# Two grouped-convolution layers on one core: TensorE's loop written out, and each transpose split over two row tiles of 64

## The chip, the cores and the metric

The kernel runs on one core of a Trainium2 chip. The metric is the device time of one execution in microseconds (us), lower is better. A core has a matrix engine (TensorE, in the rows PE; its weight loads are listed as PEld), a vector engine (VectorE, DVE), a scalar engine (ScalarE, ACT), GpSimd (POOL) and SyncE (SP), which here issues all transfers; 16 DMA engines carry these.

## The reference

`x` is fp32 of shape 32 x 56 x 56 x 512 (image, row, column, channel). Two layers follow each other, each:

```
h = relu(bn1(group_conv1x1(x, w1) + b1))      # 8 groups, 512 -> 128 channels
h = channel_shuffle(h, 8)
h = bn3(bn2(depthwise3x3(h, dw_w) + dw_b))    # SAME padding, 128 channels
h = bn4(group_conv1x1(h, w2) + b2)            # 8 groups, 128 -> 512 channels
x = relu(x + h)
```

## The kernel before, in words

Each image is cut into 4 units of 14 rows (784 pixels), 128 units in all, and a unit into 7 tiles of 112 pixels (two image rows), done as part 0 (4 tiles) and part 1 (3 tiles). The batch norms are folded into weights and biases in a short preparation. The work is a software pipeline over units. In step s TensorE does, with unit numbers behind the letters:

1. `mid_part(0)`, unit s-3: into PSUM banks 0 to 3, one for each 128 channels, go w2 of layer 0 (L306, four row tiles of 32), the bias (L310), and on top the residual x, by transposes of `x_sb` (L314). ScalarE copies them with relu to `mid_sb` in two pairs of banks (L426).
2. `conv1` of layer 1, unit s-4 (L292), then `out_part(0)`, unit s-6: banks 0 to 3 again, bias (L329), w2 of layer 1 (L336), and `mid_sb` by transposes (L341). ScalarE copies to `out_sb` in two pairs (L437).
3. `transposes` of part 0 of unit s (L282) into banks 4 to 7, copied to `xt_sb` by ScalarE (L396).
4. `mid_part(1)`, `transposes` of part 1, `out_part(1)`, and `conv1` of layer 0 for unit s (L292). ScalarE turns each conv1 result into `h_sb` (L406) and does the first of the nine depthwise taps (L416).

Banks 0 to 3 are thus filled four times in a step, and every fill but the first of all waits for ScalarE's two copies of the fill before (`mid_ready`, `o_ready`). VectorE does the eight other taps of each layer, 16 in a step, alternating between the two layers where both have work (L599). Its tap 6 waits for the first `h` part of the next unit. SyncE loads the next unit of x (L183), moves the depthwise results to a layout by 32 partitions (`q_sb`, L212), and stores the output (L188). x is on 112 partitions, the pixels of a tile; a transpose loads x (112 rows by 128 channels) as weights and streams a 112 x 112 identity past it. In `out_part` the weights are 128 x 112 of `mid_sb`, and the identity is 128 x 128.

Every engine's program has 8 steps written out, a hardware loop over 30 images of 4 steps each, and the last steps written out (`run_steps`). Lines of before:

```
tr = pe.transpose(ps[:, bank + k, TILE * t:TILE * (t + 1)],
                  x_sb[:, uv, first + t, P * c:P * (c + 1)], ident_sb[0:TILE, 0:TILE])
...
run_steps(pe, step, 0, IMAGES, TOTAL - 1 + LAG_OUT)
```

Of the kernel before, what the change touches and what calls it, by code (L numbers as in the profile page):

```python
# [8 lines left out]
ACT = mybir.ActivationFunctionType  # L9
# [4 lines left out]
IMAGES, H, W, C = 32, 56, 56, 512  # L14
# [3 lines left out]
P = 128  # L18
# [37 lines left out]

# [4 lines left out]
def conv_stack_kernel(nc, x, cols, w1, w2, masks, ident, out):  # L62
    x_v = x.rearrange("n (u t r) w c -> (n u) (r w) t c", u=UNITS, t=TILES)
    out_v = out.rearrange("n (u t r) w c -> (n u) (r w) t c", u=UNITS, t=TILES)

    with ExitStack() as ctx:
# [6 lines left out]
        x_sb = sb("x_sb", [TILE, UNITS, TILES, C])  # L73
        xt_sb = sb("xt_sb", [P, CHUNKS, UPIX])
# [70 lines left out]
        q_moved = [[sem(f"q{n}_moved_{slot}") for slot in range(2)] for n in range(LAYERS)]  # L145
        mid_filled = sem("mid_filled")
        mid_ready = sem("mid_ready")
        o_filled = sem("o_filled")
# [3 lines left out]
        Q_DMAS = 16 * (P // QUAD)  # L152

# [88 lines left out]
        def _(pe):  # L242
# [29 lines left out]
            def transposes(v, uv, img, part, pair, bank, free):  # L272

                if pair == 0:
                    pe.wait_ge(x_loaded[uv][part], 16 * (img + 1))
                if free is not None:
                    pe.wait_ge(*free)
                first, n = PARTS[part]
                for k in range(2):
                    c = 2 * pair + k  # L280
                    for t in range(n):
                        tr = pe.transpose(ps[:, bank + k, TILE * t:TILE * (t + 1)],  # L282
                                          x_sb[:, uv, first + t, P * c:P * (c + 1)], ident_sb[0:TILE, 0:TILE])
                tr.then_inc(t_filled, 1)

            def conv1(n, part, src, ready, free):
                pe.wait_ge(*ready)
                if free is not None:
                    pe.wait_ge(*free)
                a, b = span(part)  # L290
                for c in range(CHUNKS):
                    mm = pe.matmul(ps[QUAD * c:QUAD * (c + 1), C1_BANK[n] + part, 0:b - a], w1_sb[:, n, c, :],  # L292
                                   src[:, c, a:b], start=True, stop=True)
                mm.then_inc(c1_filled[n], 1)

            def mid_part(s, u, i, part, free):
# [15 lines left out]
                for c in range(CHUNKS):  # L312
                    for t in range(n):
                        tr = pe.matmul(ps[:, c, TILE * t:TILE * (t + 1)],  # L314
                                       x_sb[:, uw, first + t, P * c:P * (c + 1)], ident_sb[0:TILE, 0:TILE],
                                       start=False, stop=True, is_transpose=True, skip_group_check=True)
                    if c % 2 == 1:
                        tr.then_inc(mid_filled, 1)

            def out_part(s, u, i, part, free):  # L320
                uz, slot = (u - LAG_OUT) % UNITS, (u - LAG_OUT) % 2
# [16 lines left out]
                for r in range(CHUNKS):  # L338
                    for t in range(n):
                        cut = slice(TILE * (first + t), TILE * (first + t + 1))  # L340
                        tr = pe.matmul(ps[0:TILE, r, P * t:P * (t + 1)], mid_sb[:, uz, r, cut], ident_sb[:, :],  # L341
                                       start=False, stop=True, is_transpose=True, skip_group_check=True)
                    if r % 2 == 1:
                        tr.then_inc(o_filled, 1)

            def step(s, u, i):
# [11 lines left out]
                if back:  # L358
                    src = mid_sb[:, (u - LAG_C1) % UNITS, :, :]
                    conv1(1, 0, src, (mid_ready, 4 * v + 2), (xt_ready, 4 * s) if active(s, 1) else (h_ready[1], 2 * v))  # L360
                    conv1(1, 1, src, (mid_ready, 4 * v + 4), None)
# [16 lines left out]
                if here:  # L378
                    if isinstance(s, int) and s == 0:
                        prepare()  # L380
                        pe.wait_ge(bias_ready, 1)
                    conv1(0, 0, xt_sb, (xt_ready, 4 * s + 3), None)
                    conv1(0, 1, xt_sb, (xt_ready, 4 * s + 4), None)

            pe.wait_ge(params_loaded, 16 * 2)
            run_steps(pe, step, 0, IMAGES, TOTAL - 1 + LAG_OUT)

        @block.scalar
        def _(act):
            def x_pair(v, part, pair, bank):  # L390
                act.wait_ge(t_filled, 4 * v + 2 * part + pair + 1)
                if not isinstance(v, int) or v > 0:

                    act.wait_ge(c1_filled[0], 2 * (v - 1) + part + 1)
                a, b = span(part)
                nc.scalar.copy(xt_sb[:, 2 * pair:2 * pair + 2, a:b], ps[:, bank:bank + 2, 0:b - a])\  # L396
                  .then_inc(xt_ready, 1)

            def h_part(n, v, uv, part, old):
                act.wait_ge(c1_filled[n], 2 * v + part + 1)  # L400
                if old:

                    act.wait_ge(taps_done[n], LATER_TAPS * (v - 2))
                a, b = span(part)
                r0 = 1 + ROWS * uv + a // W
                nc.scalar.activation(  # L406
                    h_sb[n][:, r0:r0 + (b - a) // W, 1:1 + W],
                    ps[:, C1_BANK[n] + part, 0:b - a].rearrange("p (r w) -> p r w", w=W),
                    ACT.Relu, bias=shift_c[:, HIDDEN, BN * n:BN * n + 1]).then_inc(h_ready[n], 1)
# [268 lines left out]
```

## Time and profile before

| | |
|---|---|
| median of 3 runs | 2179.09 us (2177.63 to 2180.6) |
| the profiled execution | 2179.11 us, of which the span of its instructions 2177.3 us |
| TensorE busy | 2113.1 us (97%) |
| VectorE busy | 1976.9 us (91%) |
| ScalarE busy | 1716.3 us (79%) |
| DMA | 514.60 MB, queue q1 busy 85.6% of 16 engines' span |

Busy shares are averages over the span. What sets the pace is read from one step: which engine has no gap in it, and what ends the gaps of the others.

### The profile page before, as it was taken

Reading aid. Unit: us, or ns where it says so; the run is one execution under the profiler, and the core shown is the slowest. Engines: PE = TensorE matmul, PEld = TensorE weight load, DVE = VectorE, ACT = ScalarE, POOL = GpSimd, SP = SyncE. Lnnn points to the kernel's source line nnn. Section 1 sums busy time; section 2 is a strip of 40 time slices with the busy share of each in tenths; the row PEclk is TensorE's granted clock in tenths of the full one; section 3 lists DMA queues with packets and bytes.
Section 4 is the critical chain, followed back from the end, with each engine's and each line's share of the span. In section 5 each row is a group of like instructions: output and inputs, shape, how many; then the busy total and the mean of one; then the engine's idle time right before and its main releaser. Section 6 shows DMA issues by size and latency. Waiting matters only on the chain.

```text
span 2177.3 us, 67542 instructions
## 1 busy us (share of the span) xinstructions
PE 2113.1 (97%) x26146; PEld 1584.5 (73%) x26146; DVE 1976.9 (91%) x2135; ACT 1716.3 (79%) x2307; POOL 6.9 (0%) x9
## 2 busy tenths in 40 slices
PE   4899999999999999999999999999999999999996
PEld 2677777777777777777777777777777777777765
DVE  5899999999999999999999999999999999999993
ACT  2788888888888888888888888888888888888864
POOL 1000000000000000000000000000000000000000
PEclk7999999999999999999999999999999999999999
DMA  4589889899898898889889888889889899899854
GB/s 112 156 249 252 242 246 250 242 245 250 242 246 249 243 246 250 243 244 250 243 245 249 243 245 249 242 246 249 243 246 248 243 247 248 243 247 249 244 174 156
DMA packets 259739, 514.60 MB, mean 236 GB/s; under 512 B 25984, under 2 KB 26240, under 8 KB 259712
## 3 DMA queue, kind: packets, MB, share of 16 engines
q1 hardware_dynamic: 259712, 514.22, 85.6%
q8 instruction: 19, 0.31, 0.1%
q14 instruction: 8, 0.07, 0.0%
HBM read 205.84 MB, written 205.52 MB: 189 GB/s over the span
## 4 chain that ended last, share of the span: by engine, by line
PE 94%; DVE 2%; ACT 1%; DMA 1%; SPq 1%; issue 0%; ACTq 0%; DVEq 0%
PE ps L341 19%; PE ps L314 17%; PE ps L292 17%; PE ps L282 15%; PE ps L306 10%; PE ps L336 9%; PE ps L329 5%; PE ps L310 2%; DVE acc_sb L599 1%; DMA q_sb<-acc_sb 1%; ACT out_sb L437 1%; SPq L212 1%; DMA x_sb<-x 0%; ACT mid_sb L426 0%; PE ps L269 0%
## 5 line engine op out<-in xcount | busy, mean ns | idle before, releaser
L599 DVE SCALAR_TENSOR_TENSOR acc_sb<-h_sb,taps_sb,acc_sb 128x784 f32<-128x784 f32 x2048 | 1952.6, 1028 | 154.3 <-ACT h_sb L406 147.1
L437 ACT ACTIVATE out_sb<-ps 112x1024 f32<-112x1024 f32 (+1 forms) x512 | 441.5, 914 | 233.5 <-PE ps L341 233.5
L426 ACT ACTIVATE mid_sb<-ps 128x896 f32<-128x896 f32 (+1 forms) x512 | 394.2, 822 | 137.0 <-PE ps L314 137.0
L341 PE MATMUL ps<-ident_sb,mid_sb 128*112 128x128 f32 x3584 | 447.9, 277 | 0.0
L314 PEld LDWEIGHTS ps<-ident_sb,x_sb 112*128 112x128 f32 x3584 | 347.3, 142 | 104.2 <-issue 104.2
L341 PEld LDWEIGHTS ps<-ident_sb,mid_sb 128*112 128x112 f32 x3584 | 385.3, 134 | 33.7 <-issue 0.2
L314 PE MATMUL ps<-ident_sb,x_sb 112*128 112x112 f32 x3584 | 401.1, 264 | 0.0
L396 ACT COPY xt_sb<-ps 128x896 f32<-128x896 f32 (+1 forms) x512 | 392.8, 829 | 9.6 <-PE ps L282 9.2
L282 PE MATMUL ps<-ident_sb,x_sb 112*128 112x112 f32 x3584 | 388.1, 260 | 10.6 <-DMA x_sb<-x 8.4
L282 PEld LDWEIGHTS ps<-ident_sb,x_sb 112*128 112x128 f32 x3584 | 358.7, 142 | 14.4 <-issue 12.7
L406 ACT ACTIVATE h_sb<-ps,shift_c 128x448 f32<-128x448 f32 (+1 forms) x512 | 273.8, 586 | 53.4 <-PE ps L292 34.3
L416 ACT ACTIVATE acc_sb<-h_sb,taps_sb 128x784 f32<-128x784 f32 x256 | 243.7, 952 | 22.4 <-DMA q_sb<-acc_sb 3.9
L306 PE MATMUL ps<-q_sb,w_sb 32*128 32x448 f32 (+1 forms) x2048 | 241.7, 541 | 10.0 <-ACT out_sb L437 5.5
L336 PE MATMUL ps<-w_sb,q_sb 32*112 32x128 f32 x7168 | 240.0, 268 | 0.0
L336 PEld LDWEIGHTS ps<-w_sb,q_sb 32*112 32x112 f32 x7168 | 233.1, 172 | 6.7
L292 PE MATMUL ps<-xt_sb,w_sb 128*32 128x448 f32 (+1 forms) x2048 | 196.4, 501 | 9.4 <-DVE out_sb L586 8.3
L292 PE MATMUL ps<-mid_sb,w_sb 128*32 128x448 f32 (+1 forms) x2048 | 195.1, 499 | 0.0
L310 PE MATMUL ps<-ones_rows,bias_rows 32*128 32x448 f32 (+1 forms) x1024 | 168.3, 639 | 0.0
L306 PEld LDWEIGHTS ps<-q_sb,w_sb 32*128 32x128 f32 x2048 | 80.2, 183 | 97.7 <-ACT out_sb L437 36.9
L329 PE MATMUL ps<-bias_wide,ones_rows 32*112 32x512 f32 (+1 forms) x1024 | 119.3, 454 | 14.9 <-DMA q_sb<-acc_sb 8.9
L292 PEld LDWEIGHTS ps<-xt_sb,w_sb 128*32 128x32 f32 x2048 | 53.4, 109 | 97.2 <-issue 82.5
L329 PEld LDWEIGHTS ps<-bias_wide,ones_rows 32*112 32x112 f32 x1024 | 45.6, 168 | 102.5 <-ACT mid_sb L426 52.3
(61 smaller groups left out, 160.5 us busy)
## 6 DMA issues: line engine op xcount, KB each, us to landing
x_sb<-x SPq DMA_DIRECT2D x128, 896.0 KB, 6.0
out<-out_sb SPq DMA_DIRECT2D x128, 896.0 KB, 4.9
q_sb<-acc_sb SPq DMA_DIRECT2D x1024, 98.0 KB, 4.5
x_sb<-x SPq DMA_DIRECT2D x128, 672.0 KB, 5.7
out<-out_sb SPq DMA_DIRECT2D x128, 672.0 KB, 4.0
out_sb<-w SPq DMA_DIRECT2D x1, 128.0 KB, 5.7
ident_sb<-ident SPq DMA_DIRECT2D x1, 64.0 KB, 2.5
out_sb<-w SPq DMA_DIRECT2D x4, 16.0 KB, 4.3
```

What stands on the lines that cost most here:

```text
L282: tr = pe.transpose(ps[:, bank + k, TILE * t:TILE * (t + 1)], x_sb[:, uv, first + t, P * c:P * (c + 1)], ident_sb[0:TILE, 0:TILE])
L292: mm = pe.matmul(ps[QUAD * c:QUAD * (c + 1), C1_BANK[n] + part, 0:b - a], w1_sb[:, n, c, :], src[:, c, a:b], start=True, stop=True)
L306: pe.matmul(ps[:, r, 0:b - a], w2_sb[rows, 0, :], q_sb[0][rows, slot, a:b], start=True, stop=False, skip_group_check=True)
L314: tr = pe.matmul(ps[:, c, TILE * t:TILE * (t + 1)], x_sb[:, uw, first + t, P * c:P * (c + 1)], ident_sb[0:TILE, 0:TILE], start=False, stop ...
L329: pe.matmul(ps[0:TILE, r, 0:P * n], ones_rows[rows, 0:TILE], bias_wide[rows, 0:n, :].rearrange("p t c -> p (t c)"), start=True, stop=False ...
L336: pe.matmul(ps[0:TILE, r, P * t:P * (t + 1)], q_sb[1][rows, slot, cut], w2_sb[rows, 1, :], start=False, stop=False, skip_group_check=True)
L341: tr = pe.matmul(ps[0:TILE, r, P * t:P * (t + 1)], mid_sb[:, uz, r, cut], ident_sb[:, :], start=False, stop=True, is_transpose=True, skip_ ...
L396: nc.scalar.copy(xt_sb[:, 2 * pair:2 * pair + 2, a:b], ps[:, bank:bank + 2, 0:b - a])\
L406: nc.scalar.activation(h_sb[n][:, r0:r0 + (b - a) // W, 1:1 + W], ps[:, C1_BANK[n] + part, 0:b - a].rearrange("p (r w) -> p r w", w=W), AC ...
L426: nc.scalar.activation(mid_sb[:, uw, 2 * pair:2 * pair + 2, a:b], ps[:, 2 * pair:2 * pair + 2, 0:b - a], ACT.Relu).then_inc(mid_ready, 1)
L437: nc.scalar.activation(dst.rearrange("p t (r c) -> p r t c", c=P), src, ACT.Relu).then_inc(o_ready, 1)
L599: nc.vector.scalar_tensor_tensor(out=total, in0=window, scalar=taps_sb[:, n, k:k + 1], in1=total, op0=ALU.mult, op1=ALU.add).then_inc(taps ...
```

## The change

Four things change.

- x lies on 128 partitions instead of 112: even image rows on partitions 0 to 55, odd rows on 64 to 119. Each load of x becomes two DMAs of 56 partitions.
- Every transpose becomes two of 64 rows (56 used for x), one in each half of the array's rows, with an identity of 56 x 56 or 64 x 64. `xt_sb` now holds even and odd rows apart, so conv1 of layer 0 has two equal parts of 392 columns, and waits for the last copy of x.
- In `mid_part` and `out_part` the two row tiles write to different banks at a time (`CROSSED`), and then change over. Before they change over TensorE waits for its own first two groups (`mid_half`, `o_half`). The first pair of banks is handed to ScalarE after the third of four groups, before it was after the second.
- TensorE's 134 steps are written out, with no loop. The other engines keep theirs.

```
+CROSSED = ((0, 1), (2, 3), (1, 0), (3, 2))
+HALF = P // 2
-        x_sb = sb("x_sb", [TILE, UNITS, TILES, C])
-        xt_sb = sb("xt_sb", [P, CHUNKS, UPIX])
+        x_sb = sb("x_sb", [P, UNITS, TILES, C])
+        xt_sb = sb("xt_sb", [P, CHUNKS, 2, TILES * W])
...
-                sp.dma_start(x_sb[:, u, t:t + n, :], x_v[v][:, t:t + n, :]).then_inc(x_loaded[u][part], 16)
+                for r in range(2):
+                    sp.dma_start(x_sb[HALF * r:HALF * r + W, u, t:t + n, :], x_v[v][r][:, t:t + n, :])\
+                      .then_inc(x_loaded[u][part], 16)
...
-                        tr = pe.transpose(ps[:, bank + k, TILE * t:TILE * (t + 1)],
-                                          x_sb[:, uv, first + t, P * c:P * (c + 1)], ident_sb[0:TILE, 0:TILE])
+                        for r in range(2):
+                            rows = slice(HALF * r, HALF * r + W)
+                            tr = pe.transpose(ps[:, bank + r, W * (n * k + t):W * (n * k + t + 1)],
+                                              x_sb[rows, uv, first + t, P * c:P * (c + 1)], ident_sb[rows, rows])
...
-                for c in range(CHUNKS):
+                for k, cs in enumerate(CROSSED):
+                    if k >= 2:
+                        pe.wait_ge(mid_half, 4 * w + 2 * part + k - 1)
                     for t in range(n):
-                        tr = pe.matmul(ps[:, c, TILE * t:TILE * (t + 1)],
-                                       x_sb[:, uw, first + t, P * c:P * (c + 1)], ident_sb[0:TILE, 0:TILE],
-                                       start=False, stop=True, is_transpose=True, skip_group_check=True)
-                    if c % 2 == 1:
-                        tr.then_inc(mid_filled, 1)
+                        for r, c in enumerate(cs):
+                            rows = slice(HALF * r, HALF * r + W)
+                            tr = pe.matmul(ps[:, c, TILE * t + W * r:TILE * t + W * (r + 1)],
+                                           x_sb[rows, uw, first + t, P * c:P * (c + 1)], ident_sb[rows, rows],
+                                           start=False, stop=True, is_transpose=True, skip_group_check=True)
+                    tr.then_inc(mid_half if k < 2 else mid_filled, 1)
...
-                    conv1(0, 0, xt_sb, (xt_ready, 4 * s + 3), None)
-                    conv1(0, 1, xt_sb, (xt_ready, 4 * s + 4), None)
+                    for part in range(2):
+                        conv1(0, part, xt_sb[:, :, part, :], (xt_ready, 4 * s + 4), None)
...
-            run_steps(pe, step, 0, IMAGES, TOTAL - 1 + LAG_OUT)
+            for s in range(TOTAL + LAG_OUT):
+                step(s, s % UNITS, s // UNITS)
...
-                    act.wait_ge(c1_filled[0], 2 * (v - 1) + part + 1)
+                    act.wait_ge(c1_filled[0], 2 * v)
```

`out_part` changes as `mid_part` does, with `o_half`, and h0 rows are written every second row.

## Rows read from the trace of the kernel before

**Rows 1.** The page: DMA queues with packets and MB, issues with landing time.

```profile
q1 hardware_dynamic: 259712, 514.22, 85.6%
q8 instruction: 19, 0.31, 0.1%
...
HBM read 205.84 MB, written 205.52 MB: 189 GB/s over the span
...
q_sb<-acc_sb SPq DMA_DIRECT2D x1024, 98.0 KB, 4.5
```

**Rows 2.** Busy time by stretch: us, engines, granted clock, DMA share, GB/s.

```profile
400.00:2000.00 1600.00, 1600.00 (x19984) 1203.91 (x19976) 1491.45 (x1569) 1309.76 (x1763) 0.00 (x0) 1.00 0.89 246
...
2125.00:2151.00 26.00, 19.13 (x268) 14.29 (x260) 18.24 (x18) 14.05 (x18) 0.00 (x0) 1.00 0.52 165
```

**Rows 3.** TensorE, ScalarE and SyncE in one step: start, us, line, count.

```profile
1003.58 0.18 PEld L329 LDWEIGHTS ps<-bias_wide,ones_rows 32*112 32x112 f32 x4 [0.55 <-ACT mid_sb L426]
...
1003.90 1.05 PE L336 MATMUL ps<-w_sb,q_sb 32*112 32x128 f32 x32
...
1004.88 1.72 PEld L341 LDWEIGHTS ps<-ident_sb,mid_sb 128*112 128x112 f32 x16
...
1006.00 1.94 ACT L437 ACTIVATE out_sb<-ps 112x1024 f32<-112x1024 f32 x2 [0.72 <-PE ps L341]
...
1008.30 0.31 PEld L306 LDWEIGHTS ps<-q_sb,w_sb 32*128 32x128 f32 x8
...
1009.23 1.16 PEld L314 LDWEIGHTS ps<-ident_sb,x_sb 112*128 112x128 f32 x12 [0.33 <-issue]
...
1010.44 1.31 PE L282 MATMUL ps<-ident_sb,x_sb 112*128 112x112 f32 x12
...
1011.28 2.41 SPq L212 DMA_DIRECT2D q_sb<-acc_sb  x4
...
1011.68 0.18 PEld L329 LDWEIGHTS ps<-bias_wide,ones_rows 32*112 32x112 f32 x4
...
1012.71 1.28 PEld L341 LDWEIGHTS ps<-ident_sb,mid_sb 128*112 128x112 f32 x12
...
1015.61 0.31 PEld L306 LDWEIGHTS ps<-q_sb,w_sb 32*128 32x128 f32 x8 [0.55 <-issue]
...
1016.78 1.35 PEld L314 LDWEIGHTS ps<-ident_sb,x_sb 112*128 112x128 f32 x14 [0.48 <-issue]
```

**Rows 4.** VectorE's own timeline over four steps.

```profile
1015.94 15.22 DVE L599 SCALAR_TENSOR_TENSOR acc_sb<-h_sb,taps_sb,acc_sb 128x784 f32<-128x784 f32 x16 [1.54 <-ACT h_sb L406]
1032.27 15.23 DVE L599 SCALAR_TENSOR_TENSOR acc_sb<-h_sb,taps_sb,acc_sb 128x784 f32<-128x784 f32 x16 [1.11 <-ACT h_sb L406]
```

**Rows 5.** Waits, 130 to 2110 us: total, times, longest.

```profile
ACT out_sb L437 <- PE ps L341: 204.4, 243, 2.0
...
DVE acc_sb L599 <- ACT h_sb L406: 133.1, 120, 1.5
```

**Rows 6.** Groups by line, form kept apart: count, busy, mean ns.

```profile
L341 PEld LDWEIGHTS ps<-ident_sb,mid_sb 128*112 128x112 f32 x3584 | 385.3, 134 | 33.7 <-issue 0.2
L282 PEld LDWEIGHTS ps<-ident_sb,x_sb 112*128 112x128 f32 x3584 | 358.7, 142 | 14.4 <-issue 12.7
...
L292 PEld LDWEIGHTS ps<-mid_sb,w_sb 128*32 128x32 f32 x2048 | 53.4, 109 | 80.8 <-issue 31.9 <-ACT mid_sb L426 31.2
...
L245 PEld LDWEIGHTS ps<-cols_sb,out_sb 128*128 128x128 f32 x2 | 0.3, 191 | 0.0
```

**Rows 7.** The preparation on TensorE: matmuls with 128 weight columns.

```profile
12.86 0.38 PE L245 MATMUL ps<-cols_sb,out_sb 128*128 128x108 f32 x2
...
13.08 0.39 PE L246 MATMUL ps<-cols_sb,out_sb 128*128 128x108 f32 x2
...
30.52 0.54 PEld L264 LDWEIGHTS ps<-beta_sb,w_sb 32*128 32x128 f32 x16 [3.40 <-DVE out_sb L560]
```

**Rows 8.** VectorE in the ramp, and its last taps.

```profile
93.01 37.92 DVE L599 SCALAR_TENSOR_TENSOR acc_sb<-h_sb,taps_sb,acc_sb 128x784 f32<-128x784 f32 x40 [0.46 <-ACT h_sb L406]
```

More of the change, by code:

```diff
@@ L274, in transposes @@
                 if pair == 0:
-                    pe.wait_ge(x_loaded[uv][part], 16 * (img + 1))
+                    pe.wait_ge(x_loaded[uv][part], X_DMAS * (img + 1))
                 if free is not None:
@@ L289, in conv1 @@
                     pe.wait_ge(*free)
-                a, b = span(part)
                 for c in range(CHUNKS):
-                    mm = pe.matmul(ps[QUAD * c:QUAD * (c + 1), C1_BANK[n] + part, 0:b - a], w1_sb[:, n, c, :],
-                                   src[:, c, a:b], start=True, stop=True)
+                    mm = pe.matmul(ps[QUAD * c:QUAD * (c + 1), C1_BANK[n] + part, 0:src.shape[-1]], w1_sb[:, n, c, :],
+                                   src[:, c, :], start=True, stop=True)
                 mm.then_inc(c1_filled[n], 1)
@@ L337, in out_part @@
                                   start=False, stop=False, skip_group_check=True)
-                for r in range(CHUNKS):
+                for k, cs in enumerate(CROSSED):
+                    if k >= 2:
+                        pe.wait_ge(o_half, 4 * z + 2 * part + k - 1)
                     for t in range(n):
                         cut = slice(TILE * (first + t), TILE * (first + t + 1))
[L341 to L344, printed above, removed]
+                        for h, c in enumerate(cs):
+                            rows = slice(HALF * h, HALF * (h + 1))
+                            tr = pe.matmul(ps[0:TILE, c, P * t + HALF * h:P * t + HALF * (h + 1)],
+                                           mid_sb[rows, uz, c, cut], ident_sb[rows, rows],
+                                           start=False, stop=True, is_transpose=True, skip_group_check=True)
+                    tr.then_inc(o_half if k < 2 else o_filled, 1)
             def step(s, u, i):
@@ L392, in x_pair @@
                 if not isinstance(v, int) or v > 0:
-                    act.wait_ge(c1_filled[0], 2 * (v - 1) + part + 1)
-                a, b = span(part)
-                nc.scalar.copy(xt_sb[:, 2 * pair:2 * pair + 2, a:b], ps[:, bank:bank + 2, 0:b - a])\
+                    act.wait_ge(c1_filled[0], 2 * v)
+                first, n = PARTS[part]
+                dst = xt_sb[:, 2 * pair:2 * pair + 2, :, W * first:W * (first + n)]
+                nc.scalar.copy(dst.rearrange("p k r x -> p r k x"),
+                               ps[:, bank:bank + 2, 0:2 * n * W].rearrange("p r (k x) -> p r k x", k=2))\
                   .then_inc(xt_ready, 1)
@@ L403, in h_part @@
                     act.wait_ge(taps_done[n], LATER_TAPS * (v - 2))
[L404 to L409, printed above, removed]
+                if n == 0:
+                    rows, size = slice(1 + ROWS * uv + part, 1 + ROWS * (uv + 1), 2), TILES * W
+                else:
+                    a, b = span(part)
+                    rows, size = slice(1 + ROWS * uv + a // W, 1 + ROWS * uv + b // W), b - a
+                nc.scalar.activation(h_sb[n][:, rows, 1:1 + W],
+                                     ps[:, C1_BANK[n] + part, 0:size].rearrange("p (r w) -> p r w", w=W), ACT.Relu,
+                                     bias=shift_c[:, HIDDEN, BN * n:BN * n + 1]).then_inc(h_ready[n], 1)
             def tap0(n, y, uy, halves):
```

13 lines of the change are left out of this document (9 added, 4 removed).

## The prediction

> **What bounds the kernel now.** I read the busy time by stretch first, then one step on the timeline, then the waits. In the steady stretch TensorE is busy in all 1600 us, VectorE in 1491 and ScalarE in 1310, the clock is at its upper level, 2.4 GHz, throughout, and the DMA engines are 89% busy [rows 2]. A step is 16.33 us: VectorE's groups of 16 taps begin that far apart [rows 4]. TensorE has no wait of weight there; ScalarE waits for TensorE's transposes (204.4 us for L341 alone) and VectorE waits 133.1 us for the h that follows from TensorE [rows 5]. So TensorE sets the step, and its transposes stand in it 84 times.
>
> Second in line is VectorE: 16 taps take 15.22 us as a group, whose last tap is shown at its full 1.03 us; between starts lie (15.22 - 1.03) / 15 = 0.946 us, so an unbroken step is 15.14 us [rows 4]. It has run so: 40 taps in a row in the ramp [rows 8]. ScalarE needs 1309.8 / 98 = 13.4 us a step [rows 2].
>
> **What a transpose costs, by row.** Twelve of L282 take 1.31 us, the last shown with 0.26: (1.31 - 0.26) / 11 = 95.5 ns each, for 112 moving columns. Of L341 the loads of 16 span 1.72 us, those of 12 span 1.28: 0.44 / 4 = 110 ns each, for 128 moving columns [rows 3]. The cost goes up with the moving columns (0.85 ns each) though L341 has fewer weight columns, 112 against 128. So the weight load is hidden, and it is the stream that is paid. How long is a load? A record has a fixed part: outside transposes 191 ns with 128 columns against 109 with 32 is 0.85 ns a column and 82 fixed. In transposes 142 ns with 128 and 134 with 112 columns is 0.5 a column [rows 6]; with 82 fixed, 60 ns for 128. I take 56 ns for either kind of half-transpose: x has 56 moving columns (48 ns) under a load of 53 to 60, `mid_sb` 64 moving columns (54 ns) under a shorter load.
>
> Do two row tiles run side by side? Four do: 32 matmuls of L336 with 128 columns take 1.05 us, 25 to 29 ns each, thus some 108 for four, where one alone would need 110 [rows 3]. Their loads do too: 16 loads of 128 columns in L264 with a single moving column take 0.54 us [rows 7], (0.54 - 0.18) / 15 = 24 ns each. So one old transpose, now a pair, goes from 95.5 to 56 ns for x and from 110 to 56 for `mid_sb`. Bounds: 48 ns (stream only) and 112 (tiles taking turns).
>
> **The sum for TensorE.** 56 transposes of x a step save 40 ns, 28 of `mid_sb` 54: 3.7 us. The new wait at the change-over stands before group 3. Groups 1 and 2 take 8 x 56 = 0.45 us with four tiles, and group 1 is complete 0.17 (last start) + 0.21 (a 64-column matmul's length, 0.26 less the columns saved) + 0.05 after its start: a stop of about 0.05; with three tiles about 0.10. Behind it stand only TensorE's own next groups. Four such stops are 0.3. 16.33 - 3.7 + 0.3 = 12.9 us of TensorE's own work. It is no longer the bound.
>
> **The hand-over through banks 0 to 3.** A fill can't start before ScalarE has emptied the last one, so the four fills with their copies make a chain. Before it runs 4.31, 4.72, 3.38 and 3.93 us, L306 or L329 to the next (999.28, one step before 1015.61; 1003.58, 1008.30, 1011.68, 1015.61) [rows 3]. After: biases and w2 as now, 1.17, 1.30, 0.93, 1.03; then three groups until ScalarE may begin, with start, stop and latency 0.96 with four tiles and 0.85 with three (3 x 4 x 56 or 3 x 3 x 56, plus 0.3); then two copies, 1.73, 1.94, 1.35, 1.51 (0.87 and 0.97 each, the parts in the ratio of their columns); then 0.05. Sum 14.8 us. The other copies and conv1 fit between. Each ns in a pair's cost adds 3 x (4 + 4 + 3 + 3) = 42 ns, so the chain passes VectorE's 15.14 from 64 ns a pair on.
>
> **The rest.** Writing the loop out I cost at nothing: TensorE has no idle time in 1600 us and some 24 rounds of the loop [rows 2], so the loop has no gap to give back. What it may cost, the fetch of the code, is priced below; TensorE's new slack of 2 us lies over its own stalls. conv1 of layer 0 now waits for the last copy of x; out_part(1) lies between, 1.5 us of transposes alone, so nothing. Its 392 + 392 columns are 448 + 336. SyncE issues 14 DMAs a step in place of 12, ahead of the moves of q in its queue. q lands after 4.5 us [rows 1]; that for L329 is issued at 1011.28 and wanted a step after 1003.58, at 1019.91, 8.6 us later [rows 3], so landings up to 4 us later cost nothing, and x itself has a step's time.
>
> **Result.** VectorE becomes the bound, 15.14 us a step. From the end of its unbroken run, 131 us, to the tail at 2115 lie 121.5 steps; each gives back 16.33 - 15.14 = 1.19: 145 us. The tail's waits may give 3 more, and near-ties with the chain and the DMA take some 5 back. The profiled execution took 2179.1 us, as the median, so 2179 - 145 + 2 = 2036 us.
>
> **Rivals.**
>
> *DMA decides (0.23).* 0.89 x 16.33 = 14.5 us of all 16 engines a step [rows 2], and x is 205.84 of 514.22 MB [rows 1]. If 56 partitions can't be dealt evenly over 16 engines, 14 of them carry x: 14.5 x (0.6 + 0.4 x 16 / 14) = 15.4 us. The code adds to it: 19 packets for the code as it is now, 0.1% [rows 1], with 18 steps' worth of TensorE's program; 134 steps with 1.4 times as many instructions make about ten times this, 1% of all engines. Step 15.3 to 15.9, time 2055 to 2125. Against it: packets are paid in full only while others crowd them, and the share of 0.89 is measured in a crowd. The Trainium skill ("DMA: Bandwidth & Descriptors", Why a DMA increments its semaphore by 16) says that the number of engines is the largest up to 16 that divides the slowest dimension of both sides, which for 56 is 14; no row of before has such a DMA.
>
> *The hand-over decides (0.15).* A pair costs 65 to 80 ns or stops are longer: 15.2 to 15.9 a step, 2040 to 2125.
>
> *The weight load isn't hidden (0.05).* In fp32 matmuls outside transposes 128 weight columns set the pace: L245 and L246 start two matmuls each 0.22 us apart, 110 ns each, with 108 moving columns [rows 7]. If half-transposes behave so, x pairs cost 110 and `mid_sb` 96: +0.8 and -0.4 us on TensorE, 16.7 to 17.0 a step, 2225 to 2265. The 142 ns records speak against it, and 95.5 ns for a transpose with 128 weight columns excludes a load of 110 there. The Trainium skill ("TensorE: Matmul & The Clock Gate", LDWEIGHTS) gives columns / 1.2 ns for any row count, 107 ns for 128, which is this rival; for transposes of one tile the trace disagrees (95.5), for the other fp32 matmuls it agrees.
>
> *Row tiles take turns in transposes (0.05), slower.* Then a pair is 2 x 56 = 112 ns: 56 x 16.5 + 28 x 2 ns = +1.0 us, with the stops 1.3: 17.6 x 121.5 steps, +155 us, about 2330. It decides from some 97 ns a pair on. For it: no transposes in row tiles are in the trace. Against it: loads and streams of four tiles overlap in every fp32 matmul of L336.
>
> *The clock falls (0.02)* as TensorE idles 2 us a step. At 74% busy it stayed at 2.4 GHz for 26 us in the tail [rows 2].
>
> **The numbers.** Forecast as above 0.50. Its own range is 2026 to 2056. Range for 8 in 10: 2026 to 2112, which leaves out the slow rivals and the worst of the DMA. This kernel tells 0.2% from no change, some 4 us. Slower 0.13 (the last three rivals, and 0.01 for one DMA engine that fetches all the code beside its x), same 0.02 (from the DMA too), faster 0.85.
>
> **What would show it.** Pairs 56 ns apart; VectorE without waits in the middle, 15.14 us a step; ScalarE's waits for L314 and L341 smaller; TensorE waiting for ScalarE at L306 and L329; the DMA share at 0.96 or more. Wrong if VectorE still waits for h: then the spacing of the pairs, or DMAs as releasers of L306, L329 or L282, tell which rival it is.

## The result: 2167 us, and where the forecast 143 us went

The changed kernel took 2167.44 us (median of 5 runs, 2161.52 to 2199.89), the kernel before 2180.6 us (5 runs beside it). The ratio is 0.993, with a 95% interval of 0.991 to 0.9949: faster by 0.7%, some 15 us, where I had forecast 143. The time lies outside the range of 2026 to 2112. The profiled execution was a disturbed one of 2199.89 us, so where a sum is made below I use the trace of the run e7 (2162.89 us), in which the same work ran.

The page of the changed kernel, cut to what answers to [rows 1]:

```profile
PE 1842.2 (84%) x36898; PEld 1300.3 (59%) x36898; DVE 1975.8 (90%) x2135; ACT 1699.7 (77%) x2307; POOL 6.8 (0%) x9
...
PEclk9898999999989999999999999999998999999976
DMA  5689999999989898999999899999998999999844
...
q1 hardware_dynamic: 262784, 514.23, 87.5%
q8 instruction: 291, 4.77, 1.0%
...
q_sb<-acc_sb SPq DMA_DIRECT2D x1024, 98.0 KB, 5.0
```

TensorE is busy 84% and not 97%, and VectorE, which should have become the bound, 90%: no engine is full. Queue q8, which brings instructions, moved 4.77 MB where it had moved 0.31, and the clock line has eights in it. The waits of the whole run (engine, line, releaser: us in total, times, longest):

```profile
ACT out_sb L467 <- PE ps L362: 241.8, 256, 7.8
DVE acc_sb L629 <- ACT h_sb L437: 160.3, 76, 10.2
...
PEld ps L331 <- issue: 136.5, 275, 2.5
PEld ps L318 <- ACT out_sb L467: 126.9, 125, 2.0
...
PEld ps L345 <- DMA q_sb<-acc_sb: 114.0, 93, 5.3
```

VectorE still waits for h, 160.3 us in 76 waits. My prediction named this as the sign of a failure. Yet the step that I forecast exists. Here is one, on the timeline (start, us, line, count, idle before):

```profile
999.49 18.05 DVE L629 SCALAR_TENSOR_TENSOR acc_sb<-h_sb,taps_sb,acc_sb 128x784 f32<-128x784 f32 x19
...
1000.75 1.02 PEld L362 LDWEIGHTS ps<-ident_sb,mid_sb 64*112 64x112 f32 x32
...
1001.81 1.94 ACT L467 ACTIVATE out_sb<-ps 112x1024 f32<-112x1024 f32 x2 [0.47 <-PE ps L362]
...
1003.80 0.31 PEld L318 LDWEIGHTS ps<-q_sb,w_sb 32*128 32x128 f32 x8 [1.04 <-ACT out_sb L467]
...
1005.62 1.35 ACT L456 ACTIVATE mid_sb<-ps 128x672 f32<-128x672 f32 x2 [0.26 <-PE ps L331]
...
1007.03 0.18 PEld L345 LDWEIGHTS ps<-bias_wide,ones_rows 32*112 32x112 f32 x4 [0.64 <-ACT mid_sb L456]
...
1011.73 1.09 PEld L331 LDWEIGHTS ps<-ident_sb,x_sb 56*128 56x128 f32 x32 [0.47 <-issue]
...
1014.66 0.21 PEld L345 LDWEIGHTS ps<-bias_wide,ones_rows 32*112 32x112 f32 x4 [0.88 <-DMA q_sb<-acc_sb]
...
1016.00 1.02 PEld L362 LDWEIGHTS ps<-ident_sb,mid_sb 64*112 64x112 f32 x32
```

From one L362 to the next are 15.25 us (forecast 15.14), VectorE runs 19 taps without a gap, and TensorE waits for ScalarE's copies at L318 and L345, as predicted; at the second L345 it waits for q too. L331 of 32 halves takes 1.09 us, where 16 whole transposes took 16 x 95.5 ns. The median step of the trace of e7 is 15.19 us, the mean 16.10: the mean is spoilt by steps that look different. This is what stands in such a one:

```profile
328.16 0.27 PEld L331 LDWEIGHTS ps<-ident_sb,x_sb 56*128 56x128 f32 x6 [0.34 <-issue]
...
330.86 0.72 PEld L331 LDWEIGHTS ps<-ident_sb,x_sb 56*128 56x128 f32 x18 [2.44 <-issue]
...
331.48 1.35 ACT L456 ACTIVATE mid_sb<-ps 128x672 f32<-128x672 f32 x2 [2.70 <-PE ps L331]
```

TensorE stops for 2.44 us in the middle of a group of transposes. No semaphore stands there: six have run, eighteen are to come, and the releaser is "issue". Around the stop, by stretch (columns as in [rows 2]):

```profile
326.00:328.00 2.00, 1.18 (x26) 0.79 (x22) 2.00 (x3) 2.00 (x4) 0.00 (x0) 1.00 0.99 203
328.00:330.00 2.00, 0.55 (x14) 0.27 (x6) 2.00 (x3) 0.78 (x1) 0.00 (x0) 1.00 1.00 283
330.00:335.00 5.00, 4.14 (x74) 3.77 (x76) 4.50 (x5) 2.59 (x4) 0.00 (x0) 0.66 0.60 202
335.00:342.00 7.00, 6.64 (x112) 3.68 (x116) 4.22 (x5) 5.77 (x9) 0.00 (x0) 1.00 0.83 222
```

Between 150 and 2000 us the profiled run has 30 gaps over 1.2 us in TensorE's matmuls, 55 us together, and 160 us at the lower clock. In the trace of e7 it is 21 gaps, 33 us together, and 130 us at the lower clock. Before had none of either.

I could now state a theory. TensorE's written-out program comes in blocks over the same DMA engines as the data. Split transposes are short, so TensorE uses its instructions up in bursts, and a block that is late stops it. Then the clock falls. The rivals are those of the prediction: the DMAs of 56 partitions crowd the engines, so that q and blocks are late; or the layout of x costs something else.

### The profile page after: what moved, and what is told of

The parts are those of the page before. It is cut to its first block, busy times and chain, and to the rows that moved or that the text cites. A ratio compares the mean times of both kernels' runs of the same rounds, so it can differ in the third digit from the quotient of the medians.

```text
span 2198.0 us, 88955 instructions
## 1 busy us (share of the span) xinstructions
PE 1842.2 (84%) x36898; PEld 1300.3 (59%) x36898; DVE 1975.8 (90%) x2135; ACT 1699.7 (77%) x2307; POOL 6.8 (0%) x9
## 3 DMA queue, kind: packets, MB, share of 16 engines
q8 instruction: 291, 4.77, 1.0%
## 4 chain that ended last, share of the span: by engine, by line
PE 49%; issue 14%; DMA 13%; ACT 12%; SPq 7%; DVE 3%; ACTq 1%; DVEq 0%
DMA q_sb<-acc_sb 13%; PE ps L362 9%; PE ps L331 9%; PE ps L318 8%; PE ps L352 8%; ACT out_sb L467 6%; PE ps L304 6%; ACT mid_sb L456 5%; PE ps L345 5%; SPq L223 4%; SPq L193 3%; DVE acc_sb L629 2%; PE ps L295 2%; PE ps L322 2%; ACTq L416 0%
## 5 line engine op out<-in xcount | busy, mean ns | idle before, releaser
L629 DVE SCALAR_TENSOR_TENSOR acc_sb<-h_sb,taps_sb,acc_sb 128x784 f32<-128x784 f32 x2048 | 1950.5, 1028 | 171.6 <-ACT h_sb L437 160.3
L456 ACT ACTIVATE mid_sb<-ps 128x896 f32<-128x896 f32 (+1 forms) x512 | 394.7, 822 | 158.2 <-PE ps L331 158.2
L318 PE MATMUL ps<-q_sb,w_sb 32*128 32x448 f32 (+1 forms) x2048 | 251.1, 548 | 137.4 <-ACT out_sb L467 113.3
L331 PEld LDWEIGHTS ps<-ident_sb,x_sb 56*128 56x128 f32 x7168 | 263.5, 141 | 137.2 <-issue 136.5
L331 PE MATMUL ps<-ident_sb,x_sb 56*128 56x56 f32 x7168 | 300.7, 232 | 27.9 <-issue 27.7
L437 ACT ACTIVATE h_sb<-ps,shift_c 128x392 f32<-128x392 f32 (+2 forms) x512 | 277.9, 599 | 49.3 <-PE ps L304 48.8
L295 PE MATMUL ps<-ident_sb,x_sb 56*128 56x56 f32 x7168 | 281.0, 229 | 28.0 <-issue 12.6
L362 PE MATMUL ps<-ident_sb,mid_sb 64*112 64x64 f32 x7168 | 292.9, 233 | 0.7 <-issue 0.6
L295 PEld LDWEIGHTS ps<-ident_sb,x_sb 56*128 56x128 f32 x7168 | 257.2, 144 | 34.7 <-issue 30.9
L362 PEld LDWEIGHTS ps<-ident_sb,mid_sb 64*112 64x112 f32 x7168 | 252.4, 138 | 42.0 <-issue 9.9
L352 PE MATMUL ps<-w_sb,q_sb 32*112 32x128 f32 x7168 | 266.9, 286 | 0.1
L352 PEld LDWEIGHTS ps<-w_sb,q_sb 32*112 32x112 f32 x7168 | 262.5, 188 | 5.3 <-issue 0.5
L318 PEld LDWEIGHTS ps<-q_sb,w_sb 32*128 32x128 f32 x2048 | 86.1, 185 | 245.0 <-ACT out_sb L467 126.9
L345 PE MATMUL ps<-bias_wide,ones_rows 32*112 32x512 f32 (+1 forms) x1024 | 127.6, 483 | 122.3 <-ACT mid_sb L456 67.6
L304 PE MATMUL ps<-xt_sb,w_sb 128*32 128x392 f32 x2048 | 209.0, 529 | 15.2 <-DVE out_sb L616 8.3
L322 PE MATMUL ps<-ones_rows,bias_rows 32*128 32x448 f32 (+1 forms) x1024 | 178.5, 647 | 4.5 <-issue 4.5
L345 PEld LDWEIGHTS ps<-bias_wide,ones_rows 32*112 32x112 f32 x1024 | 50.8, 179 | 214.4 <-DMA q_sb<-acc_sb 114.0
```

What stands on the lines that cost most here:

```text
L295: tr = pe.transpose(ps[:, bank + r, W * (n * k + t):W * (n * k + t + 1)], x_sb[rows, uv, first + t, P * c:P * (c + 1)], ident_sb[rows, rows])
L318: pe.matmul(ps[:, r, 0:b - a], w2_sb[rows, 0, :], q_sb[0][rows, slot, a:b], start=True, stop=False, skip_group_check=True)
L331: tr = pe.matmul(ps[:, c, TILE * t + W * r:TILE * t + W * (r + 1)], x_sb[rows, uw, first + t, P * c:P * (c + 1)], ident_sb[rows, rows], st ...
L345: pe.matmul(ps[0:TILE, r, 0:P * n], ones_rows[rows, 0:TILE], bias_wide[rows, 0:n, :].rearrange("p t c -> p (t c)"), start=True, stop=False ...
L352: pe.matmul(ps[0:TILE, r, P * t:P * (t + 1)], q_sb[1][rows, slot, cut], w2_sb[rows, 1, :], start=False, stop=False, skip_group_check=True)
L362: tr = pe.matmul(ps[0:TILE, c, P * t + HALF * h:P * t + HALF * (h + 1)], mid_sb[rows, uz, c, cut], ident_sb[rows, rows], start=False, stop ...
```

## The experiments

Each run has its ratio to the kernel before that ran beside it (some 2180 us throughout). "Stops" are gaps over 1.2 us in TensorE's matmuls from 150 to 2000 us, "at a block's end" how many of these stand where a block of 256 instructions of TensorE ends (by a count that is explained below, at the shifted code), "half clock" the time at 1.2 GHz in that stretch, "step" the mean distance of every sixteenth tap there. The last four are counted in the one trace of each run, the time is the median of its runs.

| run | us | ratio [95%] | stops: number, us | at a block's end | half clock, us | step, us |
|---|---|---|---|---|---|---|
| before | 2180 | 1 | 0 | 0 | 0 | 16.33 |
| changed (four runs; trace of e7) | 2162 to 2170 | 0.993 [0.991, 0.9949] | 21, 33 | 18 | 130 | 16.10 |
| e7_code_shifted | 2159.99 | 0.9911 [0.989, 0.9932] | 21, 33 | 18 | 130 | 16.10 |
| e1_unroll_only | 2179.16 | 0.9996 [0.9986, 1.0005] | 0 | 0 | 0 | 16.33 |
| e3_two_loads | 2186.52 | 1.0033 [1.0023, 1.0043] | 0 | 0 | 0 | 16.33 |
| e4_few_stores | 2121.71 | 0.9733 [0.9706, 0.976] | 15, 28 | 15 | 96 | 15.79 |
| e2b_split_looped | 2527.46 | 1.1625 [1.1579, 1.1671] | 56, 207 | in a loop | 434 | 19.03 |
| e5_out_only_looped | 2322.64 | 1.0659 [1.0635, 1.0684] | 26, 134 | in a loop | 147 | 17.53 |
| e6_out_only_unrolled | 2117.01 | 0.971 [0.9692, 0.9729] | 1, 1 | 0 | 0 | 15.75 |
| e8_code_shifted_64 | 2149.22 | 0.9856 [0.9819, 0.9893] | 19, 32 | 12 | 72 | 15.92 |
| e9_x_only | 2145.74 | 0.9828 [0.9803, 0.9852] | 9, 14 | 8 | 31 | 16.06 |
| e11_mid_out | 2079.50 | 0.9528 [0.9511, 0.9545] | 12, 21 | 1 | 10 | 15.48 |
| e12_all_on_112 | 2107.39 | 0.9679 [0.9655, 0.9703] | 11, 19 | 3 | 24 | 15.60 |
| e13_112_two_loads | 2151.19 | 0.986 [0.9791, 0.9929] | 13, 21 | 12 | 116 | 16.06 |

### The loop written out, alone

```
-            run_steps(pe, step, 0, IMAGES, TOTAL - 1 + LAG_OUT)
+            for s in range(TOTAL + LAG_OUT):
+                step(s, s % UNITS, s // UNITS)
```

> The kernel before with only TensorE's loop written out. Theory A (code): written-out code comes in blocks of 16 KB over the same busy DMA engines, and a late block stops TensorE for about 2 us; in this kernel TensorE sets the pace, so each stop costs its full length: some 200 blocks, 10 to 30 of them late, 2195 to 2240 us. Theory B (data: moves of q land late because x goes over 14 engines): nothing changes, 2176 to 2184 us. Theory C (the hand-over of banks 0 to 3): nothing changes.

Page and windows of this run:

```profile
q8 instruction: 207, 3.39, 0.7%
```
```profile
400.00:2000.00 1600.00, 1600.00 (x19991) 1204.18 (x19984) 1491.38 (x1568) 1310.72 (x1764) 0.00 (x0) 1.00 0.90 247
```

207 blocks come in, and TensorE is busy in all 1600 us, as in [rows 2]. In the old program no block stops TensorE. Written-out code alone costs nothing here, and Theory A, which had 10 to 30 late blocks in this run, missed. Its densest stretch, L329 to L282 with 136 loads and matmuls, takes the 4.7 us from 1003.58 to 1008.30 [rows 3]; in the changed kernel the same stretch from L345 on has 200 in some 3.4 us.

### x in two DMAs of 56 partitions, alone

```
-                sp.dma_start(x_sb[:, u, t:t + n, :], x_v[v][:, t:t + n, :]).then_inc(x_loaded[u][part], 16)
+                for r in range(2):
+                    rows = slice(W * r, W * (r + 1))
+                    sp.dma_start(x_sb[rows, u, t:t + n, :], x_v[v][rows, t:t + n, :]).then_inc(x_loaded[u][part], 16)
```

> The kernel before with each load of x as two DMAs of 56 partitions, nothing else. Theory A: 2176 to 2184 us. Theory B: the two DMAs keep fewer engines busier, q and x land later, waits of TensorE on DMAs appear and it is slower, 2190 us or more. Either way the landing times of q_sb and out tell how much the split load crowds the engines.

```profile
q1 hardware_dynamic: 262784, 514.23, 88.1%
...
q_sb<-acc_sb SPq DMA_DIRECT2D x1024, 98.0 KB, 5.0
```

q lands after 5.0 us where it took 4.5, and q1 is busier (88.1% where it was 85.6). The steady step doesn't feel it, 16.33 us as before; some 5 of the 7 us are lost in the ramp and 2 or 3 in the last steps. While TensorE is the bound and its loop needs no code from outside (19 blocks in the whole run), the rival "DMA decides" has little to act on.

### Two of seven output tiles stored, in the changed kernel

```
-                sp.dma_start(out_v[z][:, t:t + n, :], out_sb[0:TILE, slot, t:t + n, :]).then_inc(stored[slot][part], 16)
+                sp.dma_start(out_v[z][:, t:t + 1, :], out_sb[0:TILE, slot, t:t + 1, :]).then_inc(stored[slot][part], 16)
```

One tile of each part is stored, so five tiles of seven are never written.

> The changed kernel storing only one tile of each part, so that five of seven tiles of the output stay unwritten; 29% of the DMA traffic is gone. Theories A and B: code blocks and q land in time, VectorE sets the pace at 15.14 us a step, 2030 to 2060 us. Theory C (hand-over or VectorE's own waits, not DMA): 2150 us or more.

```profile
400.00:2000.00 1600.00, 1407.03 (x29223) 1001.49 (x29222) 1541.40 (x1625) 1339.74 (x1827) 0.00 (x0) 0.98 0.78 184
```

With 29% fewer bytes (367.43 MB on q1) the DMA share falls to 0.78, the waits for q at L345 from 114.0 to 56.7 us with none over 1.2 us among the stops, and some 43 us are won. But 15 stops, all at a block's end, and 96 us at the lower clock are still there, for 18 and 130 in the trace of e7. It is not the mean load of the DMA engines alone that decides whether a block is late. Theory A had expected 2030 to 2060 us, and missed.

### The transposes split, the loop kept

The changed kernel with TensorE's loop back, and a no-operation ahead of each wait whose value is in a register:

```
+                        pe.nop(nofuse=True)
...
-            for s in range(TOTAL + LAG_OUT):
-                step(s, s % UNITS, s // UNITS)
+            run_steps(pe, step, 0, IMAGES, TOTAL - 1 + LAG_OUT)
```

> The changed kernel with TensorE's loop put back; a no-operation instruction carries each wait against a register ahead of split transposes. One round of the loop is some 2,400 instructions of TensorE, against some 1,700 in the kernel before. Theory A (late code blocks in bursts of short instructions stop TensorE): if a round is held on the chip, the page shows some 20 to 30 code packets and the time is 2035 to 2060 us; if it isn't, 200 or more packets and stops at fixed places of every round, 2110 to 2250 us. Theory D (the stops belong to the split itself, its semaphores or its DMAs): 2155 to 2175 us whatever the packets.

Then the kernel before with only `out_part`'s transposes split, the loop kept (e5) and written out (e6). The edit of `out_part` is that of the change:

```
+                for k, cs in enumerate(CROSSED):
+                    if k >= 2:
+                        pe.wait_ge(o_half, 4 * z + 2 * part + k - 1)
+                        pe.nop(nofuse=True)
...
+                        for h, c in enumerate(cs):
+                            rows = slice(HALF * h, HALF * (h + 1))
```

> The kernel before, loop kept, x on 112 partitions; only the transposes of out_part are split over two row tiles. A round of TensorE's loop is some 1,930 instructions. 28 transposes a step go from 109 to 56 ns, less two stops: 16.33 - 1.5 + 0.15 = 15.0 us of TensorE, so VectorE's 15.14 sets the step. Theory A: few code packets, no stops, no fall of the clock, 2035 to 2055 us. Theory C (hand-over to ScalarE decides): its copies start later in out_part, 15.4 to 15.8 us a step, 2065 to 2115 us. If the round isn't held on the chip: over 200 packets and 2100 us or more.

> As the run with only out_part split, but TensorE's loop written out. Theory A: some 240 code packets, and where bursts of short instructions meet the end of a block, stops of 1.3 us or more with the clock at half behind them; fewer than in the changed kernel as its bursts are shorter: 2045 to 2110 us, slower than the looped one by 5 us or more. Theory D: same as the looped one within 4 us.

Page of e2b, then page of e5, then TensorE's timeline in e5 at the end of one round:

```profile
q8 instruction: 348, 5.70, 1.0%
```
```profile
q8 instruction: 312, 5.11, 1.1%
```
```profile
1033.52 1.52 PE L295 MATMUL ps<-xt_sb,w_sb 128*32 128x448 f32 x16
1042.18 1.88 PE L309 MATMUL ps<-q_sb,w_sb 32*128 32x448 f32 x8 [7.14 <-issue]
```

The loop turns out to be decisive, and I had not seen how. A round of four steps is some 1,700 instructions before (19 blocks in the whole run, so it stays in), some 1,930 in e5 and some 2,400 in e2b, and both of these fetch their code again in every round: 312 and 348 blocks. Each round of e5 has one stop of 3.8 to 7.1 us, always 928 matmuls on, at the same instruction; e2b has two, at L319 and L296, and in some rounds a third. So what the change does to the transposes needs the loop written out: e5 against e6 is 2323 against 2117 us. The Trainium skill ("Runtime: NRT & Kernel Launch", Instruction fetch mechanics) gives TensorE room for 2048 instructions, blocks of 256, and says that a branch out of the window stalls; the blocks of 16 KB agree. That a round of 1,930 doesn't stay in is not what 2048 would suggest, and the edge lies between 1,700 and 1,930 here.

e6 itself, steady stretch and transposes of `out_part`:

```profile
400.00:2000.00 1600.00, 1572.72 (x23573) 1142.26 (x23569) 1545.99 (x1626) 1347.06 (x1829) 0.00 (x0) 1.00 0.92 257
```
```profile
1006.38 1.11 PEld L349 LDWEIGHTS ps<-ident_sb,mid_sb 64*112 64x112 f32 x32
```

The loads of the old L341 group spanned 1.72 us [rows 3], these 1.11. TensorE is 98% busy and still the bound, with a step of 15.75 us: 28 of the 84 transposes alone bring 62 us, four times what the whole change brought.

### The code shifted against the work

The first try, 128 no-operations ahead of TensorE's program, left stops at the same places and the same 291 blocks, so it seems that they took no room in the code. It tells nothing on the question, and stands here for its trace of the changed kernel's work.

```
+            for _ in range(128):
+                pe.nop(nofuse=True)
```

> The changed kernel with 128 no-operation instructions ahead of TensorE's first step, half a code block of 256. Theory A: the long stops move to other matmuls, some 64 earlier in the count than before, as the ends of the blocks do, and the time is 2140 to 2190 us. Theory D: the stops stay at the same matmuls (2629, 4660, 5802 and so on, counted from the first) and the time is that of the changed kernel.

The second puts 64 transposes of the identity there, which are real instructions:

```
+            for i in range(64):
+                pe.transpose(ps[:, 0, P * (i % 4):P * (i % 4 + 1)], ident_sb[:, :], ident_sb[:, :])
```

> The changed kernel with 64 extra transposes of the identity ahead of TensorE's first step: 128 real instructions, half a code block of 256. Theory A (a code block late): counted over all of TensorE's instructions with the extra ones, the long stops stay at the same remainder of 256 (193), so they come 64 matmuls earlier in the work than in the changed kernel; 2145 to 2185 us. Theory D (a fixed place of the work stops): the same work, remainder 65.

I counted TensorE's instructions up to each stop: matmuls, weight loads and the waits that stand as instructions of their own. In the changed kernel long stops stand at 5313, 9410, 11714, 13505, 17601 and on; 21 of the 28 gaps over 1.25 us from 200 to 2030 us leave a remainder of 193 to 195 on division by 256. With the 64 extra matmuls the long stops stand at 8385, 12993, 25793, 28097 and on; 11 of 17 leave 193 or 194 again, counted with the extra instructions. A cause in the work, a wait or a bank, would have kept its place in the step. The stops moved with the code instead, so they belong to its blocks. The 13 at other remainders all stand at L345, where q is waited for.

So there are two kinds of stop, and the table counts the first apart. The records of q8 agree: over nine traces (the changed kernel's own, e7, e4, e6, e8, e9, e11, e12 and e13) 92 of the 93 stops at a block's end end 2.4 to 3.2 us after a packet of code begins, and 85 of the 93 are followed by a fall of the clock within 9 us. Of the 38 other stops 37 wait for q, and 7 are followed by a fall.

### Parts of the change, with the code written out

e9 is the changed kernel with `out_part` as before: x in two row tiles on 128 partitions, 260 matmuls a step in place of 288.

```
-                for k, cs in enumerate(CROSSED):
...
+                for r in range(CHUNKS):
...
+                        tr = pe.matmul(ps[0:TILE, r, P * t:P * (t + 1)], mid_sb[:, uz, r, cut], ident_sb[:, :],
```

> The changed kernel with out_part's transposes not split; x on 128 partitions, its transposes split, code written out. TensorE has 16.33 - 56 x 0.040 + 0.15 = 14.2 us a step, 260 matmuls instead of 288. Theory A: fewer or shorter stops than in the changed kernel, VectorE mostly sets the step: 2060 to 2150 us. Theory B (DMAs of 56 partitions land q late) adds waits of TensorE on q_sb, as in the changed kernel, and keeps it at 2120 or more.

e9 takes 2145.74 us, 20 us less than the changed kernel, with 9 stops for 21 and 31 us at the lower clock for 130. So with 28 fewer pairs 8 late blocks are left of 18. Its step of 16.06 us is nonetheless that of the changed kernel: VectorE waits for h 126 times, 117.0 us together, and q is waited for at L345 in 106.8 us. The trace tells why: the median step, without a stop, is itself 15.70 us. From fill to fill of banks 0 to 3 it is 4.11, 4.45, 3.23 and 3.93 us in the median, and three of the four begin within 0.11 us of ScalarE's last copy; the unsplit transposes of `out_part` make the chain longer, and behind `out_part(1)` TensorE's own work adds 0.49 us, as it did before.

e11 splits the transposes of `mid_part` and `out_part` alone and leaves x on 112 partitions, with one DMA a part. The row tiles of x are then 64 and 48 rows.

```
+                            rows = slice(HALF * r, min(HALF * (r + 1), TILE))
+                            tr = pe.matmul(ps[:, c, TILE * t + rows.start:TILE * t + rows.stop],
+                                           x_sb[rows, uw, first + t, P * c:P * (c + 1)], ident_sb[rows, rows],
```

> Transposes of mid_part and out_part split, those of x into xt_sb not; x stays on 112 partitions (row tiles of 64 and 48), loads as before, code written out: 260 matmuls a step. The run with out_part alone split took 15.70 us a step; 28 more pairs save 1.1 us, less stops of 0.15: 14.75, so VectorE's 15.14 sets the step, 2040 to 2060 us. Theory A: as e9_x_only it has as many instructions a step, so stops appear if they come from code alone: 2060 to 2120. Theory B: nothing of it here, as no DMA has 56 partitions: faster than e9_x_only by 5 us or more.

e12 is e11 with the transposes ahead of conv1 split in the same way, so all of the change but the layout and the loads of x:

```
+                for turn in range(2):
+                    if turn:
+                        pe.wait_ge(t_half, 4 * v + 2 * part + pair + 1)
...
+                        for r in range(2):
+                            k = (r + turn) % 2
```

> All transposes split, as in the changed kernel, but with x left on 112 partitions and loaded by one DMA a part; the x transposes cross banks with a stop of their own between. As many matmuls as the changed kernel, 288 a step. Theory A (code): the same stops, time within 25 us of the changed kernel, 2140 to 2170 us. Theory B (DMAs of 56 partitions): the waits for q_sb vanish and it is 2040 to 2100 us. Both at work: 2110 to 2140 us.

e13 is e12 with the two DMAs of 56 partitions, the edit of e3.

> The run with all transposes split and x on 112 partitions (2107 us), with one thing more: each load of x as two DMAs of 56 partitions, rows 0 to 55 and 56 to 111, as the changed kernel loads. The order of x in SBUF, the copies and all of TensorE's program stay. Theory B: of the 55 us by which the changed kernel (2162 us in its undisturbed runs) is slower than that run, most are the two DMAs, which land q later (4.4 to 5.0 us) and delay the blocks of TensorE's code: 2140 to 2170 us, with 20 to 30 stops of TensorE over 1.2 us between 150 and 2000 us where that run had 11. Rival E: they are the other parts of the layout (conv1 behind the last copy of a tile pair, halves of 392 columns, copies that read two partition ranges): then this run stays at 2097 to 2117 us with 9 to 14 stops.

The steady stretch of e11, and its queues:

```profile
400.00:2000.00 1600.00, 1526.35 (x26936) 1091.83 (x26930) 1572.63 (x1657) 1364.98 (x1864) 0.00 (x0) 1.00 0.92 260
```
```profile
q1 hardware_dynamic: 259712, 514.22, 86.7%
q8 instruction: 262, 4.29, 1.0%
...
q_sb<-acc_sb SPq DMA_DIRECT2D x1024, 98.0 KB, 4.5
```
```profile
PEld ps L336 <- DMA q_sb<-acc_sb: 137.4, 120, 5.3
```

e11 is the fastest of all, 2079.5 us. Its mean step, 15.48 us, is 0.34 above VectorE's floor of 15.14. Only one of its 12 stops is a late block, and ten wait for q. In all it waits for q longer than the changed kernel, 137.4 us for 114.0, though q lands after 4.5 us as before: these waits don't come from the DMAs of 56 partitions. The time is in the range of Theory A, but not for its reason: e9 has as many instructions, and 8 late blocks to this one.

The ten waits for q over 1.2 us in e11, and the eight in e12, all end 2.3 to 3.3 us after a packet of code begins; of the 229 other fills with the bias of `out_part` in that stretch 44 and 35 do. So a packet of code seems to delay q as well. No run separates that.

The same rows of e12 and of e13, first e12:

```profile
400.00:2000.00 1600.00, 1480.00 (x29622) 1021.71 (x29618) 1562.22 (x1647) 1356.66 (x1852) 0.00 (x0) 1.00 0.91 260
```
```profile
DVE acc_sb L617 <- ACT h_sb L424: 64.6, 46, 9.6
```
```profile
q_sb<-acc_sb SPq DMA_DIRECT2D x1024, 98.0 KB, 4.4
```

and e13:

```profile
400.00:2000.00 1600.00, 1471.33 (x28688) 1015.24 (x28692) 1513.71 (x1595) 1317.93 (x1795) 0.00 (x0) 0.97 0.93 252
```
```profile
DVE acc_sb L619 <- ACT h_sb L426: 118.8, 69, 8.8
```
```profile
q_sb<-acc_sb SPq DMA_DIRECT2D x1024, 98.0 KB, 4.7
```

The time of e13 is what the theory of crowding expected, 2140 to 2170 us: the two DMAs cost 44 us here. The rest of the layout would be some 14 (2151 to about 2165), which is hardly more than the spread of e13's own runs, 2134 to 2163. In e3 the same edit had cost 7. Rival E is out as the main cause. The number of stops is not the expected 20 to 30, it is 13 against 11. But they are of another kind: in e12 three stand at a block's end and eight wait for q, in e13 twelve of 13 stand at a block's end. So, with this program on TensorE and by one trace of each, the two DMAs of 56 partitions are what makes most blocks late, and they do it at nearly the same load (DMA share 0.93 for 0.91; e4 has 15 late blocks with two such DMAs a part at 0.78). Whether they would do so with whole transposes in written-out code was not run.

The clock goes with the kind of stop. All twelve late blocks of e13 are followed by a fall within 9 us, and all three of e12, but none of e12's eight waits for q. At the lower clock e13 spends 116 us, e12 24. At half the speed the 92 us more are worth up to 46 us, if TensorE is what others wait for, and VectorE's waits for h rose by 54. Why a wait for q of the same length leaves the clock alone stays open. The two were timed on the same chip but not in turns with each other; each had its own runs of before beside it, 2180.83 and 2178.48 us.

e12 itself, 2107.39 us, lies just under the range for "both at work", and the waits for q did not vanish as Theory B had it: 128.7 us. Against e11 it shows that splitting the other 28 transposes of x costs 28 us where it should relieve TensorE. The trace shows that it doesn't relieve it: between the two halves of each pair of banks the loads now start 0.34 us apart where pairs start 0.06 apart, as the wait at the change-over stands directly behind the group that it waits for. From first to last load these transposes take 1.49 + 1.24 us a step, where the whole ones of e11 took 1.40 + 1.02. The split also adds 28 blocks of code (290 against 262), 3 late ones for 1. Which of these makes the 28 us I didn't separate.

## Why the prediction was wrong

**What held.** The bound before, and the two next in line. The cost of a pair: in the trace of e7 pairs of `mid_sb` start 56 ns apart in the median, as predicted, and pairs of x 62, not 56. The 6 ns on 56 pairs are 0.34 us a step on TensorE and 0.13 on the chain: where I had put a load of 53 to 60 over a stream of 48, it seems to be the load of 128 columns that decides, and its upper value was the better one. Row tiles run side by side (both loads within 4 ns). The change-overs cost 0.05 us in `out_part` and 0.02 in `mid_part` with four tiles, 0.11 and 0.08 with three, for 0.05 and 0.10 predicted. A step without a stop takes some 15.2 us, and VectorE then runs nearly without a gap. The rivals on the weight load and on tiles taking turns are excluded.

**The step that failed** is in "The rest": "TensorE's new slack of 2 us lies over its own stalls". I had priced the code by its bytes, 1% of the DMA engines, and that is what q8 shows (291 packets, 1.0%). The price lies in when a block comes. A stop of 1.3 to 3.2 us in the middle of one fill isn't covered by slack spread over a step. The fills with their copies make a chain that I had at 14.8 us, and VectorE needs 15.14, so what TensorE loses inside a fill ScalarE gets late (2.70 us idle at L456 in the rows above), and then h is late. I computed the chain and the slack, and didn't put the one against the other.

**The chain was mis-sized too.** In the trace of e7 it is in the median 4.14, 4.34, 3.23 and 3.52 us from fill to fill, 15.23 in all where I had 14.8. The copies are as predicted; from the start of a fill to the first copy it takes 2.29, 2.35, 1.82 and 1.89 us where I had 2.13, 2.26, 1.78 and 1.88, and two of the four next fills begin 0.11 us after the last copy, not 0.05. So the chain had no slack at all beside VectorE, and the rival "the hand-over decides" is right of the steps without a stop (15.2 us), though not for its reasons: pairs cost 56 and 62 ns. It explains some 0.1 of the 0.96 us a step that are missing.

**The clock** was the rival at 0.02, argued from 26 us at 74% in the tail. There TensorE idled in short pieces. After late blocks it fell in 23 of 24 cases in the profiled run, and there are 30 falls in all, of 3.4 to 10.2 us each. By the trace of e7 the steady steps miss 117 us of the forecast (16.10 - 15.14 = 0.96 us a step, times 122). The 130 us at the lower level may make up to 65 of them, the late blocks some 30. These overlap, and I have no run that takes the clock alone away. The wait for q adds some 27 (next paragraph), the longer chain 11. Beside the 117, the ramp became 6 us longer than before (up to tap 128) and the last steps 5 (behind tap 1920), where I had forecast 3 less in all.

**The DMA rival** had a right cause and the wrong price. DMAs of 56 partitions do crowd the engines (q later by 0.5 us in e3, 0.3 in e13), and e13 shows what this does: blocks late, 44 us. What I had said of q itself, that it may be 4 us late at no cost, fails as well, but not by these DMAs. L345 waits for q 93 times in the changed kernel, up to 5.3 us, 114 us together, and e11 and e12 without such DMAs wait 137.4 and 128.7. Presumably with a step of 15.2 us and TensorE ahead of its copies the need comes earlier. What counts of these waits is what lasts beyond ScalarE's copy: the fill at L345 begins 0.11 us after it in the median and 0.33 in the mean of e7, some 0.2 us a step; in e11 the mean is 0.31. The Trainium skill ("DMA: Bandwidth & Descriptors", Why a DMA increments its semaphore by 16) predicts 14 engines for 56 partitions; the direction agrees, the number of engines isn't in the rows shown here. The rival's range, 2055 to 2125, still was too low, since it knew no stops.

**Writing the loop out "at nothing"** was right of the old program (e1, 0.9996) and misses that it is a condition of the rest: kept in a loop, the change would have been 16% slower (e2b).

## What to carry to other kernels

When a change makes an engine's instructions shorter and more, count its code, not only its time: whether a loop's round still stays in the instruction memory (queue q8 of the page tells at once), how fast a burst uses up a block of 256, and which DMAs share the engines with the code: one and the same program had 3 late blocks beside loads of 112 partitions and 12 beside pairs of 56. Slack per step doesn't cover a stop of 2 us inside a chain that has none to spare. Split an instruction only where its engine is the bound, and stop when it isn't: a third of the splits brought 62 us, two thirds 100, all of them with x left as it was 73, and the whole change 15.

## What the runs showed of the hardware

- A loop of some 1,700 instructions on TensorE stayed in (19 blocks in the run), one of some 1,930 was fetched anew in each round (312 blocks), with a stop of 3.8 to 7.1 us a round.
- Written-out code came as one 16 KB packet for 256 instructions, each about 1.3 us long. 92 of 93 stops at a block's end ended 2.4 to 3.2 us after a packet's start, and they stood at the same remainder of the instruction count (193 to 195 of 256).
- Two DMAs of 56 partitions in place of one of 112 took late blocks from 3 to 12 with the same program on TensorE (e12, e13, one trace each), at a DMA share of 0.91 and 0.93. With them and 0.78 there were 15 (e4).
- After 85 of the 93 late blocks the granted clock went to 1.2 GHz within 9 us, after 7 of 38 other stops over 1.2 us. In the changed kernel's profiled run it stayed there for 3.4 to 10.2 us.
- Half-transposes in two row tiles of 64: a pair each 56 ns with 112 weight columns and 64 moving, 62 ns with 128 weight columns and 56 moving.
